# Relative attention with the shift inside SBUF: where a unit's unshifted rows, query spreads and copies stand

## The diff under test

Four things change. Of the eight pairs of unshifted rows, 6 and 7 go one step later each. Copies of second rows in steps 1 and 3 go to ScalarE as those of 4 and 5 already do. Each half of the queries is spread in two steps, two heads in each: second halves in steps 0 and 1 (step 0 before), first halves in steps 5 and 6 (step 4 before). SyncE moves the wrapped rows right behind `move_behind`, ahead of the values. In the projections, two of nine stores of a sequence (constant rows) are issued by GpSimd.

```diff
-    STORES = 16 * 9
+    STORES = 16 * 7
...
-                        sp.dma_start(spare_rows(scratch["q"], b), ones[:]).then_inc(stored_qk[par], 16)
-                        sp.dma_start(spare_rows(scratch["k"], b), zeros[:]).then_inc(stored_qk[par], 16)
...
+                pool.wait_ge(spare_set, 1)
 
                 def body(b, par):
                     if has_next(b + 1):
                         ln.pool_rstd(pool, b + 2)
+                    pool.dma_start(spare_rows(scratch["q"], b), ones[:]).then_inc(spare_stored, 16)
+                    pool.dma_start(spare_rows(scratch["k"], b), zeros[:]).then_inc(spare_stored, 16)
                 over_batches(pool, body)
+                pool.wait_ge(spare_stored, 16 * 2 * B)
...
-    ACT_COPIES = (4, 5)
+    ACT_COPIES = (1, 3, 4, 5)
     TURNS = 3
-    AHEAD = [(0, 1), (2,), (3,), (4,), (5, 6), (7,), (), ()]
+    SECOND_HALVES = {0: (0, 1), 1: (2, 3)}
+    FIRST_HALVES = {5: (0, 1), 6: (2, 3)}
+    AHEAD = [(0, 1), (2,), (3,), (4,), (5,), (6,), (7,), ()]
...
                         move_behind(*unit_after(b, g, 2))
+                        move_wrapped(*unit_after(b, g, 2))
                     if unit_after(b, g, 1):
                         if not first:
                             wait_apart(sp, pv_ready, TILES * N, passed)
                         load_values(*unit_after(b, g, 1))
-                    if unit_after(b, g, 2):
-                        move_wrapped(*unit_after(b, g, 2))
...
-                def spread_queries(b, g, half):
+                def spread_queries(b, g, half, heads):
                     M = b.unit(g)
...
-                    for h in range(GROUP):
+                    for h in heads:
...
-                    last.then_inc(queries_spread, 1)
+                    if heads[-1] == GROUP - 1:
+                        last.then_inc(queries_spread, 1)
...
-                    if lag(b, s, 0) and s % UNIT == 0 and not (b.known() and b.n == 0 and s == 0):
+                    if lag(b, s, 0) and s % UNIT in SECOND_HALVES and not (b.known() and b.unit(s // UNIT) == 0):
                         unit = unit_after(b, s // UNIT, 2)
                         if unit:
-                            spread_queries(*unit, 1)
-                    if lag(b, s, 0) and s % UNIT == UNIT // 2:
+                            spread_queries(*unit, 1, SECOND_HALVES[s % UNIT])
+                    if lag(b, s, 0) and s % UNIT in FIRST_HALVES:
                         unit = unit_after(b, s // UNIT, 3)
                         if unit:
-                            spread_queries(*unit, 0)
+                            spread_queries(*unit, 0, FIRST_HALVES[s % UNIT])
```

More of the change, by code:

```diff
@@ L1501, in split, with qkv_phase @@
     return dve.tensor_tensor(lo, value, hi.bitcast(F32), ALU.subtract)
-def qkv_phase(nc, x, ident, w, scratch):
+def qkv_phase(nc, x, ident, w, scratch, spare_stored):
     SCALE = float(1.0 / np.sqrt(np.float32(HD)))
-    STORES = 16 * 9
+    STORES = 16 * 7
     FREE_BANKS = 2
@@ L1554, in qkv_phase @@
         ones_set = ph.sem("ones_set")
+        spare_set = ph.sem("spare_set")
         loads = [(wq[:], w["wq"]), (wk[:], w["wk"]), (wv[:], w["wv"]), (wp[:], w["wp"]), (bq[:], w["bq"]),
@@ L1664, in _ @@
                 dve.memset(zeros[:], 0.0)
-                dve.memset(ones[:], 1.0)
+                dve.memset(ones[:], 1.0).then_inc(spare_set, 1)
                 dve.wait_ge(loaded, all_loaded)
@@ L2144, in _ @@
                 dve.memset(o_ps[:], 0.0).then_inc(own_set, 1)
-                def spread_queries(b, g, half):
+                def spread_queries(b, g, half, heads):
                     M = b.unit(g)
-                    dve.wait_ge(queries_staged, 16 * (2 * M + half + 1))
-                    if not (b.known() and M < TURNS):
-                        wait_apart(dve, s_ready, RUN * (M - TURNS) + RUN // 2 * (half + 1), passed)
-                    for h in range(GROUP):
+                    if heads[0] == 0:
+                        dve.wait_ge(queries_staged, 16 * (2 * M + half + 1))
+                        if not (b.known() and M < TURNS):
+                            wait_apart(dve, s_ready, RUN * (M - TURNS) + RUN // 2 * (half + 1), passed)
+                    for h in heads:
                         last = dve.tensor_copy(block_of(queries[b.buffer(g)][half], h),
@@ L2159, in _ @@
                         dve.wait_ge(zeros_set, 2 * g + half + 1)
-                        spread_queries(batch(0), g, half)
+                        spread_queries(batch(0), g, half, range(GROUP))
                 def add_shifted(b, s, c):
@@ L2327, in build @@
         pieces_moved = [ph.sem(f"pieces_moved{i}") for i in range(2)]
+        spare_stored = ph.sem("spare_stored")
         first_loads = [(ident[:], a["ident"]), (iota[:], a["iota"].to_broadcast([P, EXPERTS]))]
@@ L2339, in build @@
         qkv_phase(nc, x, ident, {n: a["r_" + n] for n in ("wq", "wk", "wv", "wp", "bq", "bk", "bp", "u", "v",
-                                                          "bv", "embT", "head_mask")}, scratch)
+                                                          "bv", "embT", "head_mask")}, scratch, spare_stored)
         relative_attention_phase(nc, x, ident, scratch, pieces_moved)
```

## What the kernel has to compute

```python
def _relative_shift(x):
    b, h, s, _ = x.shape
    x = jnp.pad(x, ((0, 0), (0, 0), (0, 0), (1, 0)))
    x = x.reshape(b, h, s + 1, s)
    return x[:, :, 1:, :].reshape(b, h, s, s)
...
content_score = jnp.einsum('bhsp,bhtp->bhst', q + u, k)
pos_score = jnp.einsum('bhsp,htp->bhst', q + v, pos)
pos_score = _relative_shift(pos_score)
score = (content_score + pos_score) / jnp.sqrt(jnp.float32(P))
weights = jax.nn.softmax(score, axis=-1)
out = jnp.einsum('bhst,bhtp->bhsp', weights, val)
```

## Where the time went without the edit

| what | value |
|---|---|
| time, median of 3 runs | 3679.59 us |
| the profiled execution | 3680.32 us, span 3678.5 us |
| busy over the span | PE 83%, VectorE (DVE) 78%, ScalarE (ACT) 61%, GpSimd (POOL) 57% |
| busy from 1600 to 1800 us, in the attention | PE 180.79, DVE 175.46, ACT 165.17, POOL 157.43 of 200 us; DMA share 0.87 |
| granted TensorE clock, 1600 to 1800 us | 1.00 |
| copy back of 128 x 512 probabilities | 689 ns on DVE (14 of 16 in a unit), 566 ns on ACT (2 of 16) |
| one of the 32 moves of a unit, issue to landing | 5.8 us (median) |
| load of half the queries of a unit, issue to landing | 5.4 us (median) |
| move of the rows behind, issue to landing | 7.4 us (median) |

### Its profile

One profiled execution on the slowest core, in us unless ns is written; L12 is line 12 of the kernel. 1 busy time (PEld: TensorE's weight loads), 2 busy tenths in 40 slices (PEclk: granted clock), 3 DMA queues, 4 the chain that ended last, 5 costly groups with the idle time before them and its releaser, 6 DMA issues. The chain is left out here.

```text
span 3678.5 us, 76903 instructions
## 1 busy us (share of the span) xinstructions
PE 3042.0 (83%) x22900; PEld 2329.6 (63%) x22900; DVE 2874.5 (78%) x8528; ACT 2239.6 (61%) x3242; POOL 2090.8 (57%) x2926
## 2 busy tenths in 40 slices
PE   7996769957999544799889888898898997579994
PEld 6883358856788422466666666666666665468883
DVE  7887978877777654588888888888888886677774
ACT  3443324425677412688878887887888885257772
POOL 2221211137466511778878777777787774674664
PEclk9996679977899876799999999999999999679997
DMA  9202000001277678788888887887888885213776
GB/s 382 102 0 106 0 13 0 0 31 46 90 245 246 218 238 269 185 208 214 212 201 206 205 211 198 206 219 190 210 214 209 208 218 145 96 46 122 246 246 221
DMA packets 487330, 608.71 MB, mean 165 GB/s; under 512 B 269281, under 2 KB 328689, under 8 KB 483506
## 3 DMA queue, kind: packets, MB, share of 16 engines
q0 software_dynamic: 313088, 307.66, 33.2%
q1 hardware_dynamic: 173874, 296.60, 26.1%
HBM read 182.63 MB, written 133.17 MB: 86 GB/s over the span
## 5 line engine op out<-in xcount | busy, mean ns | idle before, releaser
L1995 POOL DMA_DIRECT2D rel_score<-rel_padded x1376 | 846.5, 624 | 249.3 <-DMA rel_padded<-rel_padded 155.9
L2099 ACT COPY rel_padded<-rel_u 128x1024 f32<-128x1024 f32 x512 | 519.4, 1015 | 216.7 <-PE rel_u L2013 191.6
L2025 PE MATMUL rel_s<-rel_keys,rel_queries 128*128 128x512 f32 x1024 | 472.2, 472 | 99.0 <-DVE rel_neg_max L2168 89.7
L2105 ACT ACTIVATE rel_score<-rel_score,rel_neg_max 128x512 f32<-128x512 f32 x688 | 493.8, 724 | 94.8 <-DVE rel_neg_max L2168 69.0
L2168 DVE CUSTOM_DVE_ANT_0 rel_score<-rel_s,rel_score 128x512 f32<-128x512 f32 x688 | 470.1, 684 | 88.1 <-PE rel_s L2025 54.4
L2013 PE MATMUL rel_u<-rel_pos,rel_queries 128*128 128x512 f32 x1024 | 434.8, 448 | 109.9 <-ACT rel_padded L2099 80.5
L2174 DVE COPY rel_score<-rel_tps 128x512 f32<-128x512 f32 x602 | 414.3, 689 | 78.5 <-PE rel_tps L2035 72.0
L1995 POOL DMA_DIRECT2D all_x<-rel_padded x672 | 413.6, 624 | 107.5 <-DMA rel_padded<-rel_padded 70.7
L2035 PE MATMUL rel_tps<-all_ident,rel_score 128*128 128x128 f32 x2752 | 361.1, 274 | 6.8 <-issue 6.3
L2035 PEld LDWEIGHTS rel_tps<-all_ident,rel_score 128*128 128x128 f32 x2752 | 324.7, 142 | 51.9 <-issue 9.5
L2025 PEld LDWEIGHTS rel_s<-rel_keys,rel_queries 128*128 128x128 f32 x1024 | 188.6, 189 | 247.2 <-DVE rel_neg_max L2168 187.1
(11 more groups left out here) (363 smaller groups left out, 6820.2 us busy)
## 6 DMA issues: line engine op xcount, KB each, us to landing
rel_score<-rel_padded POOLq DMA_DIRECT2D x1376, 128.0 KB, 5.8
all_x<-rel_padded POOLq DMA_DIRECT2D x672, 128.0 KB, 5.7
moe1a_w<-w_rows_scratch SPq DMA_DIRECT2D x78, 512.0 KB, 4.7
moe1b_w<-w_rows_scratch SPq DMA_DIRECT2D x78, 512.0 KB
expert_rows_scratch<-moe0a_zeros SPq DMA_DIRECT2D x24, 1397.5 KB, 35.3
rel_staged<-q_scratch SPq DMA_DIRECT2D x128, 128.0 KB, 5.4
rel_keys<-k_scratch SPq DMA_DIRECT2D x64, 256.0 KB, 7.1
rel_padded<-rel_padded SPq DMA_DIRECT2D x64, 224.0 KB, 7.4
```

What stands on the lines that cost most here:

```text
L1995: pool.dma_start(run_of(b.buffer(g), piece), shifted_run_of(g % 2, piece))\
L2025: pe.matmul(s_ps[c][:], queries[b.buffer(g)][z // 4][:, row * P:(row + 1) * P], keys[g % 2][:], start=True, stop=True).then_inc(s_ready, 1)
L2099: act.copy(padded[g % 2][:, 2 * z:2 * z + 2, 1:PAD_W], u_ps[:].rearrange("p (r e) -> p r e", r=2)).then_inc(u_copied, 1)
L2105: act.activation(rows, rows, ACT.Exp, bias=neg_max[:, s % 4 * 2 + c:s % 4 * 2 + c + 1], scale=-1.0).then_inc(p_done, 1)
```

## Timing with the edit

Run time went up by 1.8%.

The changed kernel takes 3742.6 us (median of 4 runs, 3741.12 to 3750.27) against 3678.4 us (4 runs): 64 us or 1.8% slower, ratio 1.0181, 95% interval 1.0163 to 1.0199. Nearly the whole loss lies in the attention phase. From its first load of queries to the first load of the phase behind it, it took 1660.7 us before (1453.55 to 3114.26) and 1722.1 us after (1453.72 to 3175.80): 61.4 us of the 63.6 us between the spans of the two profiled runs.

What follows compares the result with a forecast made beforehand. The chain bringing shifted rows in attention was taken to bind: 51.2 us for two units, 25.6 a unit, so 0.3 us more each, about 19 us over 62 units, less some 5 us in the projections: 3693 us, range 3615 to 3745.

Steps and rivals of the forecast that it cites:

- The chain of moves: Attention phase: bringing the shifted rows binds; casts free the buffer about 3.6 us later, about 19 us over 62 units.
- The chain of the kernel before: Attention phase: from a unit's first addition through casts, rows behind, wrapped rows and 32 moves to landing, 47.6 us.
- deadline: Attention phase: the two units, 50.6 us, within which the shifted rows must be brought and landed.
- the sum: Attention phase: way to the first move at 2128.10, then 20.0 us of moves and 5.8 us to land: 47.6 us.
- The engines' work: Attention phase: compute could shrink about 1.2 us a unit, 75 us over 62 units, if nothing else held it.
- The wrapped rows ahead of the values: Attention phase, SyncE's order: helps little, since the wrapped rows wait for the rows behind to land; no size given.
- Two stores fewer on SyncE: Projections: seven instead of nine stores on SyncE may give back some 5 us, with DMA queues nearly full.
- the likeliest case: Whole kernel: the predicted time of 3693 us, with slower given a chance of 0.53.

## Review

### Why the prediction was right about the way and short on the size

The main cause is shown. VectorE's casts of the second halves of the queries are what frees the single staging buffer. Split over two steps, they end 3.2 us later after a unit's start in the units read (+7.6 instead of +4.4 us; 3.3 us later in the median over 1000 us). SyncE issues its DMAs in order and has the next load of queries, which waits for that buffer, ahead of the rows behind (the rows of a unit that have to be in place, with the wrapped rows, before its 32 moves). So the rows behind, the wrapped rows and the 32 moves of a unit all start later, and the first addition two units on waits for them. The split alone, put into the kernel before, took 3759.2 us against 3678.3; the change without the split took 3643.8 us; and the change with the split, but with SyncE issuing the rows behind ahead of that load, took 3625.2 us.

Point by point:

- *The chain of moves would bind, and the change would push it by about 3.6 us.* Right in kind: the casts ended 3.2 to 3.3 us later and the first move went 3.0 us later on average (+26.1 instead of +23.1 us), and VectorE's waits for moves in 1000 us went from 13.7 to 78.8 us.
- *The chain of the kernel before takes 47.6 us of a deadline of 50.6 us, which leaves 3.0.* This term of the sum was mis-sized. It took the way from a unit's first addition to the first move from one unit (21.8 us) and the landing from the median of all moves (5.8 us). In that unit the wrapped rows went at 2121.06, 8.1 us after the rows behind and 7.0 us ahead of the first move:

```profile
2121.06 0.79 SPq L1932 DMA_DIRECT2D rel_padded<-rel_padded  x1
```

  Over the 40 units that start from 1700 to 2700 us in the same trace, the averages are: casts ended at +4.3 us, 2.2 us on to the rows behind, 9.4 us to the wrapped rows, 7.3 us to the first move, 19.7 us to issue the moves, and, where VectorE waited, 6.7 us from there to the first addition. That is 49.6 us of two units, 50.6: an average slack of 1.0 us and not 3.0. Even that average hides the units that had none: in 16 of the 40 the addition began 0.28 us after the last move had landed. After the change the same terms are 8.2 + 2.2 + 9.4 + 6.3 + 19.7 + 6.3 = 52.1 us, 26.1 us a unit, where the prediction had 25.6 and 26.3 was measured. A unit grew by 1.0 us, 62 us over 62 units, and not by 0.3 us and 19. The last term is taken from waiting units alone, and these averages leave some 0.2 us a unit unexplained.
- *The engines' work shrinks by about 1.2 us a unit.* Right in kind, hidden, and probably somewhat less: with the split kept but the rows behind issued ahead of the load, a unit took 24.3 us, 1.0 less than the 25.3 before, and up to 0.3 us of that are VectorE's waits for moves (13.7 us over 39.6 units) that the kernel before still had.
- *The wrapped rows ahead of the values help little.* This fits the averages: the wrapped rows go 9.4 us after the rows behind, before the change and after it.
- *Two stores fewer on SyncE give back 5 us in the projections.* Wrong: the attention's first load goes at 1453.72 us instead of 1453.55. In the four traces with those stores on GpSimd it goes at 1452.4 to 1454.9 us, in the two with all on SyncE at 1449.6 and 1453.6. The DMA share from 1330 to 1450 us is 0.97 both before and after the change, and VectorE's wait there for stored values went from 9.0 to 19.2 us. The Trainium skill ("DMA: Bandwidth & Descriptors", section "Issuing engines are not separate DMA queues") says that transfers run on the same DMA engines whichever engine issues them, and that issuing from several engines only saves the time to issue. The trace agrees, with those 0.97 and no gain.

The measured 3742.6 us lies just inside the predicted 3615 to 3745 us, 50 us above the likeliest case: a loss of about 13 us was forecast and 64 us was measured. The direction came from the right mechanism; that the range still held is in part luck, for its upper end was worked out from no term of the sum.

### What to carry to other kernels

Before work is spread over more steps, ask what its last part releases. Here the casts of two heads, 0.6 us of VectorE's time, went one step later, and they freed a buffer on which a queue that issues in order was waiting, with urgent transfers behind. Put the transfer that can go early ahead of the one that waits; here that swap in SyncE's order was worth 117 us. And take the slack of a chain from many turns of the loop, not from one turn and a median, and look at how many of those turns have none left.

### What was not expected of the hardware

- The larger move of the rows behind landed in 5.7 us (median) when it was issued 4.2 us after the first of the 32 moves under way, as in the kernel with SyncE's order swapped, and in 7.2 us when it was issued 10 us after it, as in the changed kernel, though the DMA share from 1600 to 1800 us was 0.86 in the first and 0.80 in the second. Why was not tried.
- The first move went 6.1 to 7.4 us on average after SyncE began to issue the wrapped rows, a transfer of 24 KB, in the five kernels in which the rows behind stand after the load of queries. One of GpSimd's moves of 128 KB landed 5.1 to 5.8 us after its issue (medians of the traces that record the landing). With the DMA share at 0.79 to 0.87, the smaller transfer was not the quicker one.
